# GpSimd's outer product in two parts, its row of keys copied by ScalarE, in a macaron block with linear attention

**Trace summary.** One profiled execution on the slowest core, in us unless ns is written; L12 is line 12 of the kernel. 1 busy time (PEld: TensorE's weight loads), 2 busy tenths in 40 slices (PEclk: granted clock), 3 DMA queues, 4 the chain that ended last, 5 costly groups with the idle time before them and its releaser, 6 DMA issues.

```text
span 656.5 us, 11517 instructions
## 1 busy us (share of the span) xinstructions
PE 483.6 (74%) x2995; PEld 376.9 (57%) x3001; DVE 465.7 (71%) x1654; ACT 247.1 (38%) x714; POOL 460.8 (70%) x444
## 2 busy tenths in 40 slices
PE   8938726991999588797779788979799399986000
PEld 4626516991898255464734455556699389965000
DVE  6893834772699299999987999978677157634921
ACT  3305103771577333242422233342177347732000
POOL 3077777777777648677776668874677777777773
PEclk9775776996899598999698998997799889999555
DMA  6999215983898200010110000012299479821421
GB/s 187 308 307 297 69 47 175 282 263 108 231 290 242 58 9 25 20 29 21 53 40 16 25 24 25 25 45 85 76 277 281 136 221 288 241 76 53 128 84 48
DMA packets 125877, 85.67 MB, mean 130 GB/s; under 512 B 10270, under 2 KB 117186, under 8 KB 125826
## 3 DMA queue, kind: packets, MB, share of 16 engines
q1 hardware_dynamic: 71938, 39.45, 20.6%
q0 software_dynamic: 12288, 25.19, 13.6%
q10 hardware_dynamic: 41600, 20.45, 10.8%
HBM read 39.70 MB, written 45.35 MB: 130 GB/s over the span
## 4 chain that ended last, share of the span: by engine, by line
POOL 35%; PE 26%; DVE 17%; issue 12%; DMA 5%; ACT 2%; SPq 1%; DVEq 0%; POOLq 0%; ACTq 0%
POOL y_tok L485 21%; POOL xs_rows L472 10%; PE bank L920 6%; PE bank L942 6%; PE bank L907 5%; DMA xs_rows<-ys_out 3%; POOL w_ring L498 3%; DVE x L1317 3%; DVE hot_slots L1397 3%; PE bank L900 3%; PE bank L721 3%; DVE num_den L1401 3%; ACT xnT L533 2%; SPq L354 1%; DVE quad_stats L1058 1%
## 5 line engine op out<-in xcount | busy, mean ns | idle before, releaser
L472 POOL DMA_INDIRECT xs_rows<-xn,slots x192 | 195.6, 1019 | 93.4 <-issue 55.1
L485 POOL DMA_INDIRECT y_tok<-ys_rows,slots x192 | 189.6, 988 | 56.5 <-issue 55.2
L638 ACT ACTIVATE hT<-bank,w_ring 128x128 f32<-128x128 f32 x312 | 92.0, 366 | 112.0 <-PE bank L920 111.3
L1285 DVE COPY xsT<-bank 128x384 f32<-128x384 f32 x104 | 57.7, 555 | 69.1 <-PE bank L900 68.5
L498 POOL TENSOR_TENSOR w_ring<-qk,v_aug 128x1152 f32<-128x1152 f32 x32 | 69.6, 2176 | 36.4 <-DVE hot_slots L1397 30.2
L1279 DVE COPY w_ring<-experts 128x257 f32 x312 | 79.7, 304 | 20.8 <-issue 20.3
L920 PE MATMUL bank<-xsT,w_ring 128*128 128x128 f32 x624 | 90.3, 282 | 4.4 <-DVE xsT L1285 4.4
L907 PE MATMUL bank<-w_ring,hT 128*128 128x128 f32 x624 | 88.1, 278 | 1.2 <-ACT hT L638 1.2
L942 PE MATMUL bank<-w_ring,tri 128*128 128x360 f32 (+1 forms) x192 | 73.3, 520 | 20.4 <-POOL w_ring L498 20.2
L920 PEld LDWEIGHTS bank<-xsT,w_ring 128*128 128x128 f32 x624 | 80.8, 198 | 5.7 <-DVE xsT L1285 5.5
L907 PEld LDWEIGHTS bank<-w_ring,hT 128*128 128x128 f32 x624 | 79.0, 194 | 2.0 <-ACT hT L638 2.0
(11 more groups left out here) (163 smaller groups left out, 692.4 us busy)
## 6 DMA issues: line engine op xcount, KB each, us to landing
xs_in<-xs_rows SPq DMA_DIRECT2D x104, 192.0 KB
ys_rows<-ys_out ACTq DMA_DIRECT2D x104, 192.0 KB
xs_rows<-ys_out SPq DMA_DIRECT2D x2, 4992.0 KB, 26.4
xs_rows<-xn,slots POOLq DMA_INDIRECT x192, 2.3
y_tok<-ys_rows,slots POOLq DMA_INDIRECT x192, 2.5
out_dram<-x SPq DMA_DIRECT2D x7, 256.0 KB, 2.4
x<-in_L_attn_x_dram SPq DMA_DIRECT2D x2, 512.0 KB, 4.2
out_dram<-x SPq DMA_DIRECT2D x4, 64.0 KB, 1.6
```

Source lines behind the costliest of these rows:

```text
L472: pool.indirect_dma_start(xs_rows[g], bass.IndirectOffsetOnAxis(slots[:, n, k:k + 1], 0), xn[:, n, :], None).then_inc(xs_scattered[g], 16)
L485: pool.indirect_dma_start(y_tok[:, g * GT + t, k, :], None, ys_rows[g], bass.IndirectOffsetOnAxis(slots[:, g * GT + t, k:k + 1], 0)).then_ ...
L638: ins = act.activation(hT[:, C % 2, u * P:(u + 1) * P], bank[2 + C % 2][:, u * P:(u + 1) * P], ACT.Gelu, bias=w_ring[:, C % RING, u, 2 * F ...
```

**Old kernel.**

| | us |
|---|---|
| kernel, median of 3 runs | 658.48 (658.18 to 660.17) |
| profiled execution | 658.29 |
| its span in the profile | 656.5 |
| PE busy | 483.6 (74%) |
| DVE busy | 465.7 (71%) |
| POOL busy | 460.8 (70%) |
| ACT busy | 247.1 (38%) |

**Reference program.**

```python
q = jax.nn.relu(q) + FEATURE_EPS
k = jax.nn.relu(k) + FEATURE_EPS
kv = jnp.cumsum(jnp.einsum('bhld,bhle->bhlde', k, v), axis=2)
k_cum = jnp.cumsum(k, axis=2)
num = jnp.einsum('bhld,bhlde->bhle', q, kv)
den = jnp.maximum(jnp.einsum('bhld,bhld->bhl', q, k_cum)[..., None], DEN_EPS)
out = num / den
```

**Patch.** POOL no longer makes one product of 16 heads x 9 rows x 8, but two: of heads 0-5 and of heads 6-15, each with 8 rows a head. The ninth row, the keys times one, is written by ACT with one more activation, between the copy of the values and the copy of the features. Each of the two products counts up `kv_ready`. PE waits for ACT's rows of keys, then ahead of its first matmul (heads 0-5) for the first product, and ahead of the second for the second.

```diff
+    OUTER_CUTS = [(0, 6), (6, HEADS)]
...
+        key_rows_ready = sem("key_rows_ready")
...
                 k = qk[:, n % 2, D:2 * D].rearrange("p (h d) -> p h d", h=HEADS)
-                pool.tensor_tensor(kv[:, n % 2, :, :, :], k.unsqueeze(2).broadcast_to([P, HEADS, HA, HD]),
-                                   v_aug[:, n % 2, :, :].unsqueeze(3).broadcast_to([P, HEADS, HA, HD]), ALU.mult
-                                   ).then_inc(kv_ready, 1)
+                for a, b in OUTER_CUTS:
+                    pool.tensor_tensor(kv[:, n % 2, a:b, 0:HD, :],
+                                       k[:, a:b, :].unsqueeze(2).broadcast_to([P, b - a, HD, HD]),
+                                       v_aug[:, n % 2, a:b, 0:HD].unsqueeze(3).broadcast_to([P, b - a, HD, HD]),
+                                       ALU.mult).then_inc(kv_ready, 1)
...
                 act.wait_ge(relu_done, n + 1)
+                act.activation(kv[:, n % 2, :, HD, :], qk_relu[:, D:2 * D].rearrange("p (h d) -> p h d", h=HEADS),
+                               ACT.Copy, bias=FEATURE_EPS).then_inc(key_rows_ready, 1)
                 act.activation(qk[:, n % 2, :], qk_relu[:], ACT.Copy, bias=FEATURE_EPS
                                ).then_inc(features_ready, 1)
...
-                    pe.wait_ge(kv_ready, n + 1)
+                    pe.wait_ge(key_rows_ready, n + 1)
                     for c, (a, b) in enumerate(HEAD_CUTS):
+                        pe.wait_ge(kv_ready, len(OUTER_CUTS) * n + min(c + 1, len(OUTER_CUTS)))
```

**Outcome.** Run time went down by 0.51%.

| | before | after |
|---|---|---|
| kernel, median of 5 runs | 658.48 (658.18 to 660.17) | 655.58 (654.51 to 656.52) |
| ratio of the times, 95% interval | | 0.9949 (0.9931 to 0.9967) |
| span of the profiled execution | 656.5 | 652.8 |
| POOL busy | 460.8 | 457.3 |
| ACT busy | 247.1 | 253.0 |

The medians are 2.9 us apart and the ratio says 3.4 us, between 2.2 and 4.5.

A forecast was written before the change was run, and what follows sets the result against it. DVE was taken to pace most of the 32 attention tiles, POOL's outer product 8. Six times 0.95, 5.7 us, less 1 us for ACT's copy, part meeting DVE, gave 4 to 5 us less: 654.0 us, between 650.5 and 657.5.

The forecast's parts named there:

- A tile where PE waits for POOL gains 0.9 to 1.0 us by the early first sum, about six times: Attention, tiles with POOL's outer product on the path: first sum begins 1.4 us earlier; six times 0.95, 5.7 us.
- Part of what is left meets DVE; what the attention gains passes on whole: After the attention's gain: DVE will bound soon; routing, scatters and experts follow in one line; 4 to 5 us less expected.
- POOL's two parts take 2.0 us, 0.1 us for the second instruction: POOL's outer product, 1152 to 1024 elements a row: parts of 0.72 and 1.21 us plus 0.1 us, 2.0 together.
- ScalarE's copy takes off 1 us where it stands on the path: ACT's extra copy, about 0.28 us a tile, costs 1 us in the first tile and tiles with a new quad.
- The other side: the second POOL instruction costs more than allowed and ScalarE's copy delays PE's burst, 661.5 us: Attention rival: costlier second POOL instruction, small copies delayed 0.1 us in each of 32 tiles; 661.5 us; slower given 0.07.

**Why the time fell by half a per cent, inside the forecast range, but by another route.**

The range (650.5 to 657.5 us) held the measured 655.58; the forecast of 654.0, 4.5 us less, was too far down by 1.6 us, and it credited the early first sum with a gain that ScalarE's row made. That the time fell inside the range is in part luck. The forecast was made of 5.7 us for the early first sum less 1 us for ScalarE's copy; the runs showed 4.71 us less waiting, nothing for the copy, and 1.67 us given back on DVE, for which the forecast had no term.

**Main cause.** ScalarE's taking over the ninth row shortens POOL's product, and POOL's product is waited for on two sides: PE's running sums wait for it, and so does DVE's next instruction that works from SBUF to SBUF, until the product ends. With ScalarE's row and one unsplit product of 1.96 us (2.17 before), the kernel took 654.91 us, ratio 0.9942 (0.9924 to 0.9960), the interval of the whole change (0.9949, 0.9931 to 0.9967) all but the same. In the two stages of the attention (from DVE's first reduction of a group of tiles to its last, 161.72 us before), this alone won 2.66 us, of which 2.24 were DVE's waits for PE and 0.42 DVE held by POOL, and the whole change 3.04. The split with its early sum thus added 0.38 us, hardly more than the 0.2 us to which a stage repeats, and the whole times show no gain from it.

**"A tile where PE waits for POOL gains 0.9 to 1.0 us by the early first sum, about six times".** The waiting was found right in sum: from the start of a tile's normalised output to the next reduction DVE needed 4.71 us less over both groups, where this term had 5.7. It came in smaller pieces over more tiles (0.34 to 0.76 us in nine tiles), since DVE met its own limit at once: a tile that had waited for POOL shrank to 4.17 us at the least, nearly all of it DVE's own work.

**"Part of what is left meets DVE; what the attention gains passes on whole".** This step failed by what it left out, that POOL comes late and holds DVE. The tiles that got shorter, 4.2 us, are shorter than POOL's round of two products and two indirect DMAs, 4.53 us. POOL then starts late, and its product ends up to 2.1 us after DVE's reduction of 1.35 us began. DVE's next instruction from SBUF to SBUF is held until then: an addition of 8 columns took 0.60 us in place of 0.16 and ended 0.04 us after POOL. Over both groups the stretch from the reduction to the normalised output grew by 1.67 us. With the scatters of group 1 moved behind its products (one run of each kernel), this stretch shrank by 1.81 us in the changed kernel and by 0.44 in the one before, and the change was worth 2.57 us in that group in place of 1.79.

**"POOL's two parts take 2.0 us, 0.1 us for the second instruction".** They took 2.10, and one product of the same 1024 elements 1.96: 0.14 us for the second instruction. The size was nearly right and its meaning was missed. The forecast treated POOL's length as a matter of the few tiles where PE waits; it counts in every tile where DVE's next work lies in SBUF. With the split kept, the sums as early as in the change, but all nine rows on POOL (2.32 us), the kernel took 661.22 us, ratio 1.0034 (1.0021 to 1.0047): the stretch after the reduction grew by 7.23 us over the two groups, the waits for PE fell by 4.28.

**The early sum by itself.** With PE made to wait for both parts and all else as changed, the ratio was 0.9966 (0.9951 to 0.9981) and the stages 160.60 us. The early sum then wins 4.36 us of waiting and costs 2.44 us of DVE held by POOL, 1.92 us net; but two products that PE awaits together took 1.54 us more in the stages than the unsplit one (160.60 and 159.06), which is 0.14 us shorter in each tile, and the two nearly cancel.

**"ScalarE's copy takes off 1 us where it stands on the path".** It costs nothing: with the copy added to the kernel before, for nothing, the ratio was 1.0000 (0.9987 to 1.0014) and the stages 161.75 us for 161.72.

**"The other side: the second POOL instruction costs more than allowed and ScalarE's copy delays PE's burst, 661.5 us".** It did not come about: the second instruction cost 0.14 us in place of 0.1, and the copy nothing. A kernel that slow did arise, at 661.22 us, when the product was split and kept all nine rows on POOL, but by a way that the sentence does not name: the product of 2.32 us held DVE. What spared the change that was ScalarE's row, whose saving is larger than the cost of the second instruction.

The stages differ by 3.04 us, the profiled spans by 3.7. Of the rest, 0.6 us lies in the routing between the groups (41.45 and 40.86 us), where the variants also differ by something that the attention does not explain: it took 39.62 us with the unsplit product, 39.67 with PE waiting for both parts and 39.86 with the split and nine rows on POOL. In these three the 20 matmuls on idle rows that PE makes in that stretch took 4.49 us, at a granted clock of 1.00 from 342 to 350 us. In the kernel after they took 6.18 us, at 0.81 in the same window:

```profile
341.35 6.18 PE L727 MATMUL bank<-idle_rows 128*128 128x512 bf16 x20
...
342.00:350.00 8.00, 7.63 (x26) 3.41 (x25) 4.49 (x8) 1.32 (x5) 3.11 (x2) 0.81 0.05 16
```

The first row is from the timeline, the second from the windows (stretch, its length, busy time of PE, PE's weight loads, DVE, ACT and POOL, granted clock, DMA share, GB/s). The mean of 0.81 is part of the stretch at 1.2 GHz (0.50 from 343 to 345 us) and part at 2.4 (1.00 from 346 us on). How the clock comes to differ was not tested. The routing is 1.0 to 1.2 us shorter in those three variants than in the kernel after, which is why the causes are read from the stages: by the whole times alone the unsplit product can't be told from the change.

The stages are not quite free of the clock either. PE's running sums for the ninth tile of group 1, in the kernel before and then with the unsplit product:

```profile
395.85 3.90 PE L942 MATMUL bank<-w_ring,tri 128*128 128x432 f32 x6 [1.87 <-POOL w_ring L498]
...
391.38 3.56 PE L949 MATMUL bank<-w_ring,tri 128*128 128x432 f32 x6 [1.70 <-ACT w_ring L561]
```

The second row names ScalarE's copy, but POOL's product was the last that PE needed: it ended at 391.27. In other tiles these sums took 2.10 to 2.20 us; here the granted clock was 0.66 in both kernels (395 to 400 us, and 391 to 396). The wait before the ninth tile's reduction was 2.69 us in the kernel before, and 2.18 to 2.20 in the changed kernel and in its three variants. So some 0.5 us of each gain over the kernel before (3.04 us for the change, 2.66 for ScalarE's row alone, 1.12 with PE waiting for both parts) lies in one tile in which the clock had a part. The order of the causes stays the same without it.

**What to carry to other kernels.**

Place a GpSimd product beside work of VectorE that it does not hold (here the reduction and what reads PSUM), and look at where it ends: past the end of that work, each tenth of a microsecond is paid by VectorE's next instruction from SBUF to SBUF, in every tile where such a one comes next. So first make the GpSimd instruction shorter (here by giving a ninth of it to a ScalarE that was busy for 38% of the span), and split it for an early start only if the fixed cost of the second instruction still fits. And when a wait is removed from a loop of about 5 us, add up each engine's round, indirect DMAs included: the next limit may be an engine that the chain of waits does not show, since an instruction of VectorE that GpSimd holds counts there as VectorE's own time.

**What I had not expected of the hardware.**

- A VectorE instruction of 8 columns can take as long as GpSimd's product beside it has left: 0.16 us alone, 0.60 and 1.03 us beside products that ended 0.04 us before it did. A small maximum with one SBUF operand was held too (0.46 us for 0.17). A reduction of one SBUF operand (1.35 us) and additions with an operand in PSUM (0.30 us) kept their times beside the same products.
- GpSimd's product has a fixed part. The means are 0.853 us for 384 elements a row, 1.295 for 640, 1.960 for 1024 and 2.176 for 1152. That is 1.69 to 1.73 ns for each further element, and an estimate by extrapolation gives 0.19 to 0.20 us for the instruction itself.
- ScalarE's 32 further copies of 0.32 us each, some 6 us of busy time more (247.1 to 253.1, where they overlap its other work), left the time of the kernel before at a ratio of 1.0000 (0.9987 to 1.0014), with ScalarE busy for 39% of the span.
